# The query, key and value products of a decoder megakernel, 512 columns or twice 256

### What does this kernel compute?

```python
for i in range(DEPTH):                      # DEPTH = 6
    x = attn_layer(shift_tokens(x), Wqkv[i], q_scale[i], k_scale[i], Wo[i]) + x
    x = ffn_layer(shift_tokens(x), ln_g[i], ln_b[i], W1[i], b1[i], W2[i], b2[i]) + x

def attn_layer(x, Wqkv, qs, ksc, Wo):       # 16 heads of 64, window 64
    qkv = x @ Wqkv                          # 256 x 256 by 256 x 3072, per batch row
    q, k, v = jnp.split(qkv, 3, -1)
    ...
    return out @ Wo
```

### What was edited?

Each product of a unit is issued as two, over columns 0 to 255 and 256 to 511 of the same bank, with the same stationary operand. Only the very first product of a unit carries `start`; both halves of the last one carry `stop`. The number of columns moved, their order by pass and the semaphores stay.

```diff
                     for h in range(HALVES):
                         for a, w in PASSES:
-                            last = pe.matmul(bank(item)[:], xT[a][:, h, t * P:(t + 1) * P], w_qkv[w][:, h, c, g, :],
-                                             start=(h == 0 and (a, w) == PASSES[0]), stop=(h == HALVES - 1 and (a, w) == PASSES[-1]))
+
+                            for cols in (slice(0, GROUP // 2), slice(GROUP // 2, GROUP)):
+                                last = pe.matmul(bank(item)[:, cols], xT[a][:, h, t * P:(t + 1) * P], w_qkv[w][:, h, c, g, cols],
+                                                 start=(h == 0 and (a, w) == PASSES[0] and cols.start == 0),
+                                                 stop=(h == HALVES - 1 and (a, w) == PASSES[-1]), skip_group_check=True)
                     last.then_inc(unit_filled[g], 1)
```

### What does the profiler show before the change?

How to read it: one execution, slowest core, us unless ns; L and a number is a source line. 1 busy time by engine, 2 the same in 40 slices (tenths; PEclk the granted TensorE clock), 3 DMA queues, 4 the chain that set the end, 5 groups by cost and what they waited for, 6 DMA issues and landing times.

```text
span 2719.2 us, 78074 instructions
## 1 busy us (share of the span) xinstructions
PE 2634.4 (97%) x25352; PEld 2318.9 (85%) x25352; DVE 2288.1 (84%) x7689; ACT 2061.2 (76%) x6056; POOL 1391.6 (51%) x1438
## 2 busy tenths in 40 slices
PE   8879999999999999999999999999999999999996
PEld 6668888888888888888888888888888888888885
DVE  5568988888998988899888989988998988888883
ACT  4357887877888787788878878877887877787773
POOL 5345555554554555455454545545554554555550
PEclk9989999999999999999999999999999999999998
DMA  5212223414222333322244232244223242210110
GB/s 163 88 40 74 86 77 107 149 60 148 89 86 80 136 109 120 100 88 84 80 142 155 68 105 90 78 144 145 89 68 112 89 139 94 70 33 25 40 28 22
DMA packets 145508, 251.72 MB, mean 93 GB/s; under 512 B 20158, under 2 KB 84168, under 8 KB 144072
## 3 DMA queue, kind: packets, MB, share of 16 engines
q1 hardware_dynamic: 144664, 249.36, 28.0%
q10 hardware_dynamic: 688, 0.39, 0.0%
HBM read 137.72 MB, written 80.55 MB: 80 GB/s over the span
## 4 chain that ended last, share of the span: by engine, by line
PE 85%; DVE 3%; DMA 3%; issue 2%; ACT 1%; SPq 1%; POOL 1%; DVEq 0%; ACTq 0%; POOLq 0%
PE ring L970 28%; PE ring L1020 14%; PE acc L995 10%; PE acc L1035 8%; PE score L1057 7%; PE ring L1070 6%; PE ring L984 5%; PE mix L1084 4%; PE mix L1088 1%; PE mix L1086 1%; DMA xn<-res 1%; PE ring L1004 1%; PE ring L954 1%; DMA staging<-in_w_next 1%; DMA y_scratch<-res 1%
## 5 line engine op out<-in xcount | busy, mean ns | idle before, releaser
L970 PE MATMUL ring<-w_qkv,xT 128*128 128x512 f32 x3456 | 894.6, 401 | 2.3 <-DVE xT L1323 1.1
L970 PEld LDWEIGHTS ring<-w_qkv,xT 128*128 128x128 f32 x3456 | 621.4, 189 | 129.0 <-issue 1.8
L1184 ACT ACTIVATE probs<-probs,shift 128x128 f32<-128x128 f32 x1536 | 595.7, 390 | 60.0 <-DVE shift L1422 59.2
L1250 POOL TENSOR_SCALAR sums_sq<-sums_sq 128x8 f32<-128x8 f32 x384 | 108.4, 282 | 830.1 <-DVE sums_sq L1341 821.5
L1422 DVE CUSTOM_DVE_ANT_0 probs<-score,mask,query_scale 128x128 f32<-128x128 f32 x1536 | 438.9, 347 | 51.3 <-PE score L1057 47.4
L1020 PE MATMUL ring<-nT,w_up 128*128 128x256 f32 x3168 | 404.5, 280 | 3.6 <-issue 3.6
L1020 PEld LDWEIGHTS ring<-nT,w_up 128*128 128x128 f32 x3168 | 391.7, 188 | 18.9 <-issue 4.1
L1202 ACT COPY probsT<-ring 128x512 f32<-128x512 f32 x384 | 222.8, 593 | 154.8 <-issue 147.4
L1133 ACT ACTIVATE with_sin<-ring 128x512 f32<-128x512 f32 x384 | 227.8, 593 | 141.1 <-PE ring L970 140.9
L1259 POOL TENSOR_TENSOR sums_sq<-sums_sq,half 128x8 f32<-128x8 f32 x192 | 322.3, 1679 | 16.0
L1256 POOL TENSOR_TENSOR query_scale<-sums_sq,half 128x8 f32<-128x8 f32 x192 | 318.5, 1659 | 22.1 <-POOL sums_sq L1250 12.0
(11 more groups left out here) (117 smaller groups left out, 4496.2 us busy)
## 6 DMA issues: line engine op xcount, KB each, us to landing
w_parts_scratch<-staging SPq DMA_DIRECT2D x120, 519.0 KB, 3.0
staging<-in_w_next SPq DMA_DIRECT2D x60, 519.0 KB, 4.8
w_qkv<-w_parts_scratch SPq DMA_DIRECT2D x20, 1536.0 KB, 9.0
v_mid<-v SPq DMA_DIRECT2D x192, 128.0 KB, 2.3
w_up<-w_parts_scratch SPq DMA_DIRECT2D x20, 640.0 KB, 5.9
y_in<-y_scratch SPq DMA_DIRECT2D x48, 256.0 KB, 3.0
res<-y_scratch SPq DMA_DIRECT2D x48, 256.0 KB, 2.7
y_scratch<-res SPq DMA_DIRECT2D x40, 256.0 KB, 3.2
```

Source lines behind the costliest of these rows:

```text
L970: last = pe.matmul(bank(item)[:], xT[a][:, h, t * P:(t + 1) * P], w_qkv[w][:, h, c, g, :], start=(h == 0 and (a, w) == PASSES[0]), stop=(h ...
L1184: last = act.activation(probs[:, k, cols], probs[:, k, cols], ACT.Exp, bias=shift[:, k, i:i + 1], scale=-1.0, accum_out=sums[:, k, i:i + 1])
```

### How fast was the old version?

| what | value |
|---|---|
| time before, median of 3 runs | 2722.44 us (2721.55 to 2726.76) |
| the profiled execution's own time | 2721.06 us |
| its span | 2719.2 us |
| granted TensorE clock over the span | 0.99 |
| TensorE matmul busy (PE) | 2634.4 us, 97%, 25352 instructions |
| TensorE weight load busy (PEld) | 2318.9 us, 85%, 25352 instructions |
| VectorE (DVE) busy | 2288.1 us, 84% |
| ScalarE (ACT) busy | 2061.2 us, 76% |
| GpSimd (POOL) busy | 1391.6 us, 51% |
| share of PE in the chain that ended last | 85% |

### Did it help?

Change in run time: +0.59%.

The changed kernel takes 2738.72 us (median of 5 runs, 2735.71 to 2741.83) against 2721.55 us before (median of 5 runs, 2720.51 to 2726.76). The ratio is 1.0059, with a 95% interval of 1.0045 to 1.0074: 0.6% slower, about 16 us (the two medians are 17.2 us apart). The profiled execution took 2741.16 us, its span is 2737.9 us (2719.2 before), at a granted TensorE clock of 0.989 (0.99 before).

A forecast was written before the change was run, and what follows sets the result against it. TensorE was taken to bound the kernel where the change acts: 576 units, each -0.03 to +0.045 us, give -17 to +26 us on 2722.4 us, likeliest some 4 us. Predicted 2726 us, range 2706 to 2750.

The forecast's parts named there:

- the likeliest case: Projection's units: near the middle of the range, +0.007 us a unit, some 4 us in all; 2726 us predicted.
- The step that TensorE bounds the kernel where the change acts: Projection's matmuls: they waited only 2.3 us in sum, so a unit's own length counts in full, 576 times.
- The step that the load is hidden behind 256 columns almost entirely: Existing 256-column products, each with a load: twelve take 1.36 to 1.44 us, so the weight load hardly shows.
- The step that a unit of twelve takes 1.36 to 1.44 us: Projection's split unit, against 1.39 us for six matmuls: -0.03 to +0.045 us, times 576, -17 to +26 us.
- the up projection's pace: Up projection: 24 products of 256 columns take 2.72 us, 1.36 us for twelve; at this pace the kernel takes about 2706 us.
- the output projection's 120 ns: Output projection, operands arranged most like the units': 24 products take 2.87 us, 1.44 us for twelve, 120 ns a matmul.
- A fixed cost of an instruction: Split products: a possible reason for two of 256 columns taking longer than one of 512; no size given.
- The step that nothing other engines do is altered: Projection's units: the change alters nothing that other engines do; only a unit's own length on TensorE counts.
- The strongest way to the slower side: Split units run at the output projection's pace, 120 ns a matmul: 2722.4 + 26 = 2748 us.
- Within 0.2%: Whole kernel: time changes by no more than 0.2%, chance 0.43; slower by over 0.2% had 0.35, faster 0.22.

### Why the prediction held its range and missed the likeliest case

The main cause of the 16 us: a product of 512 columns took 231 ns, and the two of 256 that replace it take 118 ns each, 236 ns. That is a mean of 4.7 ns for each added matmul, 16.4 us for 3456, in a stretch that nothing but TensorE bounds. The second term is the up projection, 6.1 us: its matmuls between the split units keep a distance of 118 ns, where half of its long streams had 113 ns. The engine's busy time grew by 19.6 us in the profile. The two groups overlap with their neighbours, and the output projection's last stream had a granted clock of 1.00 for 0.66 and so took 2.6 us less, a matter of the two executions and not of the change.

- The step that TensorE bounds the kernel where the change acts, so that a unit's length counts in full, was right. The projection's matmuls waited 2.2 us in all after the change and 2.3 us before, and the span grew by 18.7 us when TensorE's busy time grew by 19.6 us.
- The step that the load is hidden behind 256 columns almost entirely was borne out. With 64 stationary columns for 128 in five of six products, the split still cost the group 13.1 us of the 16.4 us. With 384 and 128 columns in place of 256 twice, as many loads cost 123 us more, so the load is not free, only hidden: two loads started no less than 108 ns apart, and 256 columns take 113 to 118 ns. The section "LDWEIGHTS (loading the stationary operand)" of the Trainium skill's page "TensorE: Matmul & The Clock Gate" has a load last its columns divided by 1.2, 107 ns for 128. The shortest distance between the starts of two loads in the trace, 108 to 109 ns, agrees; the duration that the profile records for one load is 188 ns.
- The step that a unit of twelve takes 1.36 to 1.44 us, most likely 0.007 us more than 1.39, some 4 us in all, held in its range, with 1.41 to 1.42 us, but this is the term that was mis-sized. It measured 16.4 us / 576 = 0.028 us a unit, four times the forecast. The likeliest case was the middle between the up projection's pace and the output projection's, as if any point between were equally good. The 1.36 and 1.37 us came from streams in the faster of two paces (113 to 114 ns), and the split units never ran as a whole at that pace. In the up projection's own streams half already ran at 118 ns, which times twelve is 1.42 us, the measured unit; the rows chosen showed only the fast one, though a stream of 2.83 us stood 4 us before it in the same chain. That the time fell inside the range is owed to its upper end, the output projection's 120 ns, and to its width of 44 us; the up projection's 6.1 us, which it had at nothing, found room in it by luck.
- A fixed cost of an instruction was named as a possible reason and given no price. The measured 4.7 ns is a mean, and it is not shown to be such a cost: at 113 ns two products of 256 columns would take 227 ns, less than the 231 ns of one of 512, and a unit's growth went from 10 to 44 ns by its place. The section "Back-to-back issue gap" of the same page of the Trainium skill puts the distance of matmuls at full clock, taken without the loads of a real stream, at their columns divided by 2.4 plus 2.5 ns. By that alone the change would cost 3456 x 2.5 ns = 8.6 us, an estimate. The measured group says nearly twice that.
- The step that nothing other engines do is altered was right, but it was taken with it that all else on TensorE stays, and that missed. Splitting only the units beside the up projection took the kernel to 2733.48 us and the up projection to 411.0 us from 404.5; splitting only the other units left it at 405.2 us, and the kernel at 2727.11 us.
- The strongest way to the slower side was 120 ns a matmul, 2748 us: the direction was right, and the pace came close, 118 ns; 2738.72 us lies between that and the 2726 us forecast. Within 0.2% was held the most likely outcome, and 0.6% slower came.

What is not settled: why the split units run at 118 ns and not at 113 ns, whether a part of the 4.7 ns (at most the 3.3 us between 16.4 and 13.1) is the length of the load, whether the rest belongs to the added matmul or to its load instruction, and what sets the streams between 113 and 118 ns. Of that last it is shown that the form of the units around them matters: the 113 ns were lost with those units split (411.0 us), lost also with whole products of 64 stationary columns in the same instructions as before (411.1 us), and mostly regained with split products of 64 (403.2 us). But that alone doesn't decide it, since in the kernel before the first and the second stream of a step both follow a unit of the same form and run at 118 and 113 ns.

### What carries over to other kernels?

Where TensorE is busy 97% of the time, use the widest product that a bank takes: halving 512 columns cost a mean of about 5 ns for each matmul added, and a cut with a piece of 128 columns cost 50 ns a pair, because its load could no longer hide. When the cost of a new form is read off its neighbours, look at several places of each, since one group's mean may hold two paces; and multiply the spread by the count before calling it small. Count also the untouched streams on the same engine: here they had about a quarter of what was lost (6.1 us beside 16.4).

### What did the runs show of the hardware that was not expected?

- Streams of identical matmuls (128 x 128 stationary, 256 columns) hold one of two steady distances, 113 or 118 ns, from the seventh of their 24 matmuls on at the latest and mostly from the first, at a granted clock of 1.00 in both. Changes of form or order in the matmuls around them moved streams from one to the other; what decides is open. The up projection's busy time was 403.2 us with 74 of its 92 long streams at 113 ns and 411.1 us with 3 of them.
- Only one load runs ahead: each starts 2 to 3 ns after the start of the matmul before its own, and two loads of 128 columns start at least 108 ns apart. A matmul's start can be recorded 53 to 59 ns after the start of its own load (384 columns behind 128); the delay then shows up in the distance to the next matmul, 226 ns where 384 columns with their load in time took 174 ns.
